# Attention result kept transposed to the output product, softmax inverses by way of DMA

### What does this kernel compute?

```python
rel = pos[None, :] - pos[None, :].T
scores = einsum('bhqd,bhkd->bhqk', q, k) / sqrt(16) + alibi_slopes[:, None, None] * rel
ctx = einsum('bhqk,bhkd->bhqd', softmax(scores), v)     # 4 x 2048 x 256
x = layernorm(x + ctx @ Wo + bo)
h = silu(fp4(x) @ fp4(w_gate).T) * (fp4(x) @ fp4(w_up).T)        # 704 wide
x = layernorm(x + fp4(h) @ fp4(w_down).T)
```

### Which lines change?

The two sets of transposes are gone. `ctxT` keeps its 4 heads of 17 rows by 512 queries; SyncE stores the 4 rows of sums to DRAM, loads them back as 128x16, VectorE takes the reciprocal of that in its order ahead of the reduction of group 5, and SyncE stores the inverses and broadcasts them over the 16 rows of each head. GpSimd multiplies, and 4 stores write the result transposed. The last stage loads it so, as the fixed operand of the product with `Wo`. ScalarE's copy into `ctxT` waits for the multiplication of the step before. The ring keeps the place at tick 10 as an empty one, and SyncE's loop over units is written out.

```diff
-CTX_TICK = HG * 2 + 2
+FREE_TICK = HG * 2 + 2
+INVERT_GROUP = 5
...
+                def invert_den(it, j):
+
+                    step = 2 * it + j
+                    sp.wait_ge(ctx_copied, step + 1)
+                    for h in range(HG):
+                        sp.dma_start(scratch["den"][h:h + 1, :], ctxT[32 * h + D:32 * h + D + 1, :]).then_inc(den_stored, 16)
+                    sp.wait_ge(den_stored, HEAD_DMAS * (step + 1))
+                    sp.dma_start(den[:], scratch["den"].rearrange("h (a c) -> (h a) c", a=P // HG)).then_inc(den_loaded, 16)
+                    sp.wait_ge(ctx_rden, step + 1)
+                    sp.dma_start(scratch["inverse"].rearrange("h (a c) -> (h a) c", a=P // HG), rden[:]).then_inc(inverse_stored, 16)
+                    sp.wait_ge(inverse_stored, 16 * (step + 1))
+                    for h in range(HG):
+                        sp.dma_start(inverse[32 * h:32 * h + D, :],
+                                     scratch["inverse"][h, :].partition_broadcast(D)).then_inc(inverse_loaded, 16)
...
                 def store_ctx(it, j):
                     sp.wait_ge(ctx_norm, 2 * it + j + 1)
                     d = cdst[bass.ds(unit(it) // NG, 1), bass.ds((it % 2) * 2 + j, 1), bass.ds(unit(it) % NG, 1)]
-                    sp.dma_start(d.rearrange("b c g p t e -> p (b c g t) e"), ctxn[:]).then_inc(ctx_stored, 16)
+                    for h in range(HG):
+                        sp.dma_start(d[:, :, :, h * D:(h + 1) * D, :].rearrange("b c g e t -> (b c g e) t"),
+                                     ctxn[32 * h:32 * h + D, :]).then_inc(ctx_stored, 16)
...
                     for i in range(4):
                         it, j = 2 * u + i // 2, i % 2
                         if not (first and i == 0):
+                            invert_den(*((it, 0) if j else (it - 1, 1)))
                             store_ctx(*((it, 0) if j else (it - 1, 1)))
                         if not (last and i == 3):
                             store_max(*after(it, j))
...
+                def normalise(step, first):
+
+                    if not first:
+                        pool.wait_ge(ctx_stored, HEAD_DMAS * step)
+                    pool.wait_ge(inverse_loaded, HEAD_DMAS * step + HEAD_DMAS)
+                    nc.gpsimd.tensor_tensor(ctxn[:], ctxT[:], inverse[:], ALU.mult).then_inc(ctx_norm, 1)
...
-                            if t == CTX_TICK and not first:
-                                n = RING_AT["ctx", 0]
-                                ring_free(n, step, exps, first)
-                                pe.wait_ge(ctx_copied, step)
-                                for c in range(QT):
-                                    mm = nc.tensor.transpose(ring[n % 3][:, c * P:(c + 1) * P],
-                                                             ctxT[:, c * P:(c + 1) * P], keep["ident"][:])
-                                mm.then_inc(ctx_tr, 1)
...
                 def copy_ctx(step):
                     act.wait_ge(pv, KT * (step + 1))
+                    if not (isinstance(step, int) and step == 0):
+                        act.wait_ge(ctx_norm, step)
                     nc.scalar.copy(ctxT[:], pvbank[:]).then_inc(ctx_copied, 1)
...
+                def invert(step):
+
+                    dve.wait_ge(den_loaded, 16 * step + 16)
+                    nc.vector.reciprocal(rden[:], den[:]).then_inc(ctx_rden, 1)
...
-                at = EARLY + (CTX_TICK + 1) // 2
+                at = EARLY + PER_GROUP * INVERT_GROUP
...
                     for n in range(EARLY, SLOTS):
                         if n == at and not first:
-                            norm_ctx(step - 1, isinstance(it, int) and step == 1)
+                            invert(step - 1)
                         reduce_slot(slots, n)
...
-                    for dst, src in ((cx, scratch["ctx"]), (xn, io["x"])):
-                        sp.dma_start(dst[:, j2, :], src[bass.ds(n * P, P), :]).then_inc(in_loaded[j2], 16)
+                    sp.dma_start(cx[:, j2], cv[:, :, bass.ds(n * P, P)]).then_inc(in_loaded[j2], 16)
+                    sp.dma_start(xn[:, j2, :], io["x"][bass.ds(n * P, P), :]).then_inc(in_loaded[j2], 16)
...
-                        for k in range(2):
-                            mm = nc.tensor.transpose(HB[:, k * P:(k + 1) * P], cx[:, j2, k * P:(k + 1) * P], ident[:])
-                        mm.then_inc(s["c_tr"], 1)
...
-                            mm = nc.tensor.matmul(OB[:, 0:E], cT[:, k * P:(k + 1) * P], wo[:, k, :], start=k == 0, stop=k == 1)
+                            mm = nc.tensor.matmul(OB[:, 0:E], cx[:, j2, k, :], wo[:, k, :], start=k == 0, stop=k == 1)
...
-                        nc.scalar.copy(cT[:], HB[:, 0:2 * P]).then_inc(s["cT_done"], 1)
...
-        "ctx": nc.dram_tensor("context", (TOK, E), f32, kind="Internal").ap(),
+        "den": nc.dram_tensor("softmax_den", (HG, QC), f32, kind="Internal").ap(),
+        "inverse": nc.dram_tensor("softmax_inverse", (HG, QC), f32, kind="Internal").ap(),
+        "ctx": nc.dram_tensor("context", (E, TOK), f32, kind="Internal").ap(),
```

More of the change, by code:

```diff
@@ L61, in ring_order @@
                 order.append(("maxt", 0))
-            if HG * g + h == CTX_TICK:
-                order.append(("ctx", 0))
+            if HG * g + h == FREE_TICK:
+                order.append(("free", 0))
             order.append(("score", HG * g + h))
@@ L384, in attend_block @@
         ctxT = sb("ctxT", [P, QC])
-        ctxn = sb("ctxn", [P, QT, HG * D])
-        rden = sb("rden", [P, QT, HG])
+        ctxn = sb("ctxn", [P, QC])
+        den, rden = sb("den_by_query", [P, HG * QC // P]), sb("inverse_by_query", [P, HG * QC // P])
+        inverse = sb("inverse_by_row", [P, QC])
         smax = sb("slot_max", [P, SLOTS])
@@ L398, in attend_block @@
         pv, v_ready, ones_ready = sem("pv_done"), sem("v_ready"), sem("ones_ready")
-        ctx_copied, ctx_tr, ctx_rden = sem("ctx_copied"), sem("ctx_transposed"), sem("ctx_rden")
-        ctx_norm, ctx_stored = sem("ctx_normed"), sem("ctx_stored")
+        ctx_copied, ctx_rden, ctx_norm, ctx_stored = sem("ctx_copied"), sem("ctx_rden"), sem("ctx_normed"), sem("ctx_stored")
+        den_stored, den_loaded = sem("den_stored"), sem("den_loaded")
+        inverse_stored, inverse_loaded = sem("inverse_stored"), sem("inverse_loaded")
+        HEAD_DMAS = 16 * HG
         m_neg, m_hi, m_lo, m_tr = sem("m_neg"), sem("m_hi"), sem("m_lo"), sem("m_transposed")
@@ L478, in store_max @@
                     sp.dma_start(dst.rearrange("r a h t -> r (a h) t"), mrows[:, :]).then_inc(m_rows, 16)
-                cdst = scratch["ctx"].rearrange("(b c t p) (g e) -> b c g p t e", b=B, c=S // QC, p=P, g=NG)
+                cdst = scratch["ctx"].rearrange("(g e) (b c t) -> b c g e t", b=B, c=S // QC, g=NG)
+                def invert_den(it, j):
[11 more added lines that the diff above has]
+                                     scratch["inverse"][h, :].partition_broadcast(D)).then_inc(inverse_loaded, 16)
                 def store_ctx(it, j):
@@ L510, in four_steps @@
                             store_max(*after(it, j))
[L512 to L515, removed]
+                for u in range(UNITS):
+                    four_steps(u, u == 0, u == UNITS - 1)
+                invert_den(LAST, 1)
                 store_ctx(LAST, 1)
-                sp.wait_ge(ctx_stored, 16 * STEPS)
+                sp.wait_ge(ctx_stored, HEAD_DMAS * STEPS)
             @block.gpsimd
@@ L523, in _ @@
                 nc.gpsimd.memset(ones[:], 1.0).then_inc(v_set, 1)
-                pool.wait_ge(v_set, 3)
+                nc.gpsimd.memset(inverse[:], 0.0).then_inc(v_set, 1)
+                pool.wait_ge(v_set, 4)
                 def copy(it, j):
@@ L531, in copy @@
                     nc.gpsimd.tensor_copy(vb[j][:, :, :, 0:D], src.rearrange("p t (h d) -> p t h d", h=HG)).then_inc(v_ready, 1)
+                def normalise(step, first):
[3 more added lines that the diff above has]
+                    nc.gpsimd.tensor_tensor(ctxn[:], ctxT[:], inverse[:], ALU.mult).then_inc(ctx_norm, 1)
                 for j in range(2):
                     copy(0, j)
-                with pool.Fori(1, LAST + 1) as it:
+                for j in range(2):
+                    pool.wait_ge(pv, KT * (1 + j))
+                    copy(1, j)
+                    normalise(j, j == 0)
+                with pool.Fori(2, LAST + 1) as it:
                     for j in range(2):
@@ L538, in _ @@
                         copy(it, j)
+                        normalise(2 * it + j - 2, False)
+                for j in range(2):
+                    normalise(2 * LAST + j, False)
             @block.tensor
@@ L588, in ring_free @@
                         pe.wait_ge(exped, exps + (t + 1))
[L589 to L592, removed]
+                    elif what == "maxt":
                         pe.wait_ge(m_evac, step + 2)
@@ L675, in _ @@
                 pv_group(TICKS * (STEPS - 1), 1, KT - 1)
```

(29 more changed lines are left out.)

### What does the profiler show before the change?

How to read it: one execution, slowest core, us unless ns; L and a number is a source line. 1 busy time by engine, 2 the same in 40 slices (tenths; PEclk the granted TensorE clock), 3 DMA queues, 4 the chain that set the end, 5 groups by cost and what they waited for, 6 DMA issues and landing times. The chain is left out here.

```text
span 3766.0 us, 117960 instructions
## 1 busy us (share of the span) xinstructions
PE 3603.0 (96%) x44716; PEld 1849.0 (49%) x44716; DVE 3171.6 (84%) x3808; ACT 2655.1 (71%) x4945; POOL 576.6 (15%) x843
## 2 busy tenths in 40 slices
PE   9979999999998999999999999998999998999998
PEld 5514444444444444444354444444444435777776
DVE  7879898979897988898888979897989947888887
ACT  5628787878787878787787878787878883333433
POOL 0000000000000000000000000000000005777776
PEclk9969999999999999999999999999999998999999
DMA  7740202020202020111202020202020001111110
GB/s 207 188 69 5 40 5 39 6 40 5 39 5 40 5 40 15 30 27 19 39 5 39 5 40 5 39 5 40 5 39 7 5 5 48 42 39 40 42 40 24
DMA packets 103720, 129.59 MB, mean 34 GB/s; under 512 B 42604, under 2 KB 95492, under 8 KB 100252
## 3 DMA queue, kind: packets, MB, share of 16 engines
q1 hardware_dynamic: 103334, 123.41, 16.3%
HBM read 80.91 MB, written 41.94 MB: 33 GB/s over the span
## 5 line engine op out<-in xcount | busy, mean ns | idle before, releaser
L722 DVE TENSOR_REDUCE slot_max<-max_bank 128x1 f32<-128x1024 f32 x2048 | 2419.2, 1220 | 387.0 <-PE max_bank L545 382.6
L711 ACT ACTIVATE probs<-ring 128x512 f32<-128x512 f32 x4096 | 2238.3, 599 | 552.9 <-PE ring L545 502.0
L545 PE MATMUL ring<-q_stack,k_stack 104*32 104x512 bf16 x16384 | 1518.7, 383 | 69.4 <-issue 62.9
L545 PE MATMUL max_bank<-k_stack,q_stack 102*32 102x512 bf16 x16384 | 1321.1, 386 | 28.9 <-DMA k_stack<-k_parts 20.5
L576 PE MATMUL pv_bank<-probs,v_step 128*32 128x512 f32 x8192 | 1097.7, 598 | 26.4 <-issue 26.2
L545 PEld LDWEIGHTS ring<-q_stack,k_stack 104*32 104x32 bf16 x16384 | 500.3, 95 | 714.9 <-ACT probs L711 277.2
L545 PEld LDWEIGHTS max_bank<-k_stack,q_stack 102*32 102x32 bf16 x16384 | 503.8, 97 | 658.2 <-issue 284.2
L528 POOL TENSOR_TENSOR v_step<-ones 128x64 f32<-128x64 f32 x64 | 19.6, 305 | 2760.8 <-PE pv_bank L576 2760.7
L576 PEld LDWEIGHTS pv_bank<-probs,v_step 128*32 128x32 f32 x8192 | 279.1, 111 | 199.7 <-issue 34.6
L943 PE MATMUL gu_bank<-gate_up_T,xqT 128*128 128x352 f32 x1024 | 328.4, 464 | 1.6 <-ACT xqT L1035 1.5
L943 PEld LDWEIGHTS gu_bank<-gate_up_T,xqT 128*128 128x128 f32 x1024 | 185.4, 190 | 97.5 <-ACT xqT L1035 12.9
(11 more groups left out here) (100 smaller groups left out, 2020.2 us busy)
## 6 DMA issues: line engine op xcount, KB each, us to landing
k_stack<-k_parts SPq DMA_DIRECT2D x96, 256.0 KB
q_parts<-parts_q SPq DMA_DIRECT2D x64, 192.0 KB, 2.9
k_parts<-parts_k SPq DMA_DIRECT2D x64, 192.0 KB, 3.1
q_stack<-q_parts SPq DMA_DIRECT2D x15, 768.0 KB
xT<-in_xT SPq DMA_DIRECT2D x16, 512.0 KB, 3.8
context<-ctxn SPq DMA_DIRECT2D x64, 128.0 KB, 2.0
ctx_in<-context SPq DMA_DIRECT2D x64, 128.0 KB, 2.1
x_in<-in_x SPq DMA_DIRECT2D x64, 128.0 KB, 2.1
```

Source lines behind the costliest of these rows:

```text
L545: mm = nc.tensor.matmul(out[32 * s:32 * s + 32, cols:cols + QC], lhs[0:rows, at + 32 * s:at + 32 * s + 32], rhs[0:rows, rhs_at:rhs_at + QC ...
L711: nc.scalar.activation(probs[:, t % (2 * HG), :], ring[RING_AT["score", t] % 3][:], ACT.Exp).then_inc(exped, 1)
L722: nc.vector.tensor_reduce(smax[:, n:n + 1], mbank[n % 2][:], axis=AX.X, op=ALU.max).then_inc(mslot, 1)
```

### How long did it take before?

| what | value |
|---|---|
| median of 3 runs | 3763.78 us (3762.6 to 3766.06) |
| the profiled execution, its own time | 3767.81 us |
| its span in the trace | 3766.0 us |
| busy, share of the span | TensorE 96%, VectorE 84%, ScalarE 71%, GpSimd 15% |
| TensorE busy from 300 to 3080 us (attention) | 2688.00 of 2780.00 us |
| TensorE busy from 3100 to 3700 us (last stage) | 583.05 of 600.00 us |
| `slot_max` reductions on VectorE | 2048 of 1220 ns, 2419.2 us |
| landing of the store of `ctxn`, 960 to 1190 us | median 2.0 us, longest 16.6 us |

### Faster or slower?

The kernel now needs 0.74% more time.

| what | before | after |
|---|---|---|
| median | 3763.78 us | 3795.46 us (3792.51 to 3799.26, 5 runs) |
| ratio over all runs, with its 95% interval (of the medians alone 1.0084) | | 1.0074 (1.0062 to 1.0087): slower, by under 1% |
| the profiled execution, its own time | 3767.81 us | 3792.57 us |
| its span | 3766.0 us | 3790.6 us |

What follows compares the result with a forecast made beforehand. It took TensorE's work to set the pace in plain steps and a chain over VectorE, GpSimd and ScalarE to hold the last stage; 3764 - 44 + 95 + 13 - 3 = 3825, shaded to 3815 us, between 3735 and 3870.

Steps and rivals of the forecast that it cites:

- TensorE's saving in a plain step: Plain attention steps: without the transposes TensorE saves about 0.69 us a step, 44 us over 64.
- The stretches with loads: Unit starts: sums queue behind the loads, VectorE's reciprocal waits; 5 to 8 us more at each of 14 units, about 95 us.
- the clock: Unit starts: TensorE runs at half clock after its standstill; the clock's recovery is included in the about 95 us.
- The chain after the last step: After the last attention step: the chain gets some 13 us longer.
- The last stage: Product with `Wo` gets 0.2 us earlier and waits, as the gate product waits for `xqT`: nothing counted, at most 14 us.
- a term of -3 us: In the forecast's sum, tied to no place in the kernel: 3 us less, no reason given.
- the lowering by 10 us: At the end of the forecast, for the whole kernel: the sum of 3825 us shaded to 3815 us.

### Why was the prediction right, and which of its terms were off?

The prediction was slower, 3815 us between 3735 and 3870; the median is 3795.46 us. The main cause of the loss is the one it named: VectorE's reciprocal stands in order ahead of a group of reductions and waits there for sums that queue behind the loads of the next unit. With only the reciprocal moved five groups later, and every transfer left in its order, the kernel took 3756.36 us, which gives back 39.1 us, more than the 31.7 us that the change had cost. The Trainium skill, page "DMA: Bandwidth & Descriptors", section "Queues, rings and completion order", says that a DMA engine takes the descriptors of one issuing queue in ring order. The trace agrees: the rows of sums issued at 975.2 us behind the loads were in DRAM only at 993.4 us, and with the loads issued behind them the same store took 2.0 us (971.0 to 973.0 us).

**TensorE's saving in a plain step** was put at 0.69 us, 44 us in all. It was 0.42 us (42.49 to 42.07 us), 20.4 us over 48 steps. The 0.69 us was right for the transposes themselves. Missed was the ring: the place that the transposes had filled is kept empty, so that for one turn two banks serve in place of three, and the score product behind it waits for an exponential. The two products around that place take 0.84 us in place of 0.60 us, which is nearly all of what is missing. In the median of 40 plain steps the time from the start of the one to the start of the other went from 0.91 to 0.44 us, and not to the 0.22 us of the other groups. This is read from the trace; a ring without the empty place was not tried.

**The stretches with loads** were put at 5 to 8 us more at each of 14 units, 95 us. The mean went from 52.28 to 55.14 us, and with plain steps 0.42 us shorter that is 3.3 us, 46 us in all. The mechanism and its hour were right (sums back 27 us after the unit's start in the forecast; in the traced unit the reciprocal ran 25 us after the first load was issued). The size was not: TensorE stood still for 5.36 us for its own instructions in the same unit, and waited only 2.28 us for VectorE on top. Over the run VectorE waited 121 us within steps for the sums, and TensorE in these stretches only 23.1 us for VectorE (none before the change, none with the reciprocal late). The forecast had counted a part of this overlap, and too little of it. The rest of the 46 us fits the clock, which the forecast had named too: in the 14 stretches the granted clock was at its lower level, 1.2 GHz, for 131 us after the change, 85 us before it and 99 us with the reciprocal late. At half the clock half of the 46 us more is lost, 23 us, by an estimate.

**The chain after the last step** was put at 13 us and cost 8.6 us. The transfers and the multiplication take about 10 us from the first store of sums (3125.7 us) to the issue of the result's (3135.8 us), but the transposes and the two operations of VectorE that stood there before are gone.

**The last stage** was put at nothing, and it was 0.9 us shorter, which says nothing: three executions with the same last stage took 643.5 to 646.2 us for it. TensorE's weight loads there waited 12.9 us for ScalarE's copy into `xqT` before and 27.9 us after: the 15 us of transposes turned into 15 us of waiting. With two unread transposes a tile put back, the wait was 12.8 us again and the stage 646.3 us against 645.6 us. TensorE looks busy throughout (583 of 600 us), yet others set its pace. The prediction's reason, that the copy hangs on a chain over VectorE, GpSimd and ScalarE which keeps its length, fits the traces; the copy is not a link of that chain. With the copy moved forward on ScalarE its wait went to 1.4 us, and 50 tiles took 485.8 us, against 485.7 us with it in its place and 485.8 us before the change. The loop read from that trace takes 9.72 us a tile between GpSimd and VectorE, with one operation of ScalarE.

**The rest of the sum.** The first stretch between two stores of row maxima was 3.5 us shorter after the change, and what shortened it was not tried. The sum has a term of -3 us and is lowered by 10 us at its end, both without a row or a reason.

So the direction and the mechanism were right, and the nearness of the number is in part luck. The forecast came out 20 us high because errors pulled against each other: the loss at the units was half of what was forecast (46 for 95 us), the saving in the steps under two thirds (0.42 for 0.69 us a step, 26 for 44 us by an estimate over the 62 steps of these stretches), and the lowering by 10 us helped.

### What carries over to other kernels?

An instruction that waits for a transfer, on an engine that works in order, is to be placed by the latest return of that transfer, beside the largest loads on the same queue, not by its usual one: here the store of the sums took 2 us in most steps (from 1028.7 to 1030.7 us) and 14 to 22 us in one of four (18 us from 975.2 to 993.4 us). Before counting on work that leaves a full engine, look at what ends its next weight load; here it was a wait of 0.3 us for another engine, and the 0.22 us a tile that was freed was waited away. A ring of buffers with a place left empty is, for one turn, a shorter ring. And the engine that sets the pace need not be the busiest: from 3300 to 3700 us after the change TensorE was busy 398 of 400 us, VectorE 345 and GpSimd 317, and the loop that the trace shows around the tile runs between the last two.

### What was not expected of the hardware?

Two short standstills of TensorE went with a long stretch at the lower clock. In the unit whose loads begin at 969.5 us it stood 5.4 and 2.3 us, and from 988 to 1000 us the granted clock was 0.50 to 0.54; before the change, with one standstill, it was 0.50 to 0.59 from 978 to 984 us.

TensorE's waits that nothing in the profile's other engines ends are 92 us before and 98 us after the change, which is no difference: two more executions with the same attention code have 92 and 102 us. They stand in the stretches with loads and not in the plain steps, and the trace shows what ends them. After the change each of the 26 over 0.3 us in attention ends 1.3 to 2.6 us after a block of 16 KB has landed on the queue that the profile calls instruction. In plain steps such blocks start 5.6 to 9.8 us apart, 7.8 us in the median; beside the loads none starts from 971 to 986 us, and TensorE stands from 984.3 to 989.6 us. With the loads issued 7 to 12 us later some standstills came later with them: those that begin more than 25 us after the store of the row maxima grew from 5.8 us in 3 to 55 us in 14. Others did not: in every second unit one of about 3 us begins 5.5 us after that store, also where the loads begin only later. So a part of these waits goes with the loads and a part does not. The Trainium skill, page "Runtime: NRT & Kernel Launch", section "Instruction fetch mechanics", says that each engine fetches its instructions in blocks over a DMA queue of its own, and that the cost is mostly hidden. In the plain steps of this trace it is; beside the loads it is not, by up to 7.0 us at once.
